# Layer norms image by image, with the deviation on 128 partitions and a bf16 spread of three parts

**Trace summary.** One profiled execution on the slowest core, in us unless ns is written; L12 is line 12 of the kernel. 1 busy time (PEld: TensorE's weight loads), 2 busy tenths in 40 slices (PEclk: granted clock), 3 DMA queues, 4 the chain that ended last, 5 costly groups with the idle time before them and its releaser, 6 DMA issues. The chain is left out here.

```text
span 3214.3 us, 126718 instructions
## 1 busy us (share of the span) xinstructions
PE 3002.3 (93%) x50228; PEld 2287.5 (71%) x50228; DVE 2526.3 (79%) x12073; ACT 1753.0 (55%) x5562; POOL 1056.6 (33%) x2518
## 2 busy tenths in 40 slices
PE   6799999999957989999999999999999999789987
PEld 2366665666513339999999999999999999455654
DVE  5699999999854767878777778888888888598772
ACT  2599999999803144444444444444444444344443
POOL 2378787787600012222222222222222222000000
PEclk9899999999968985555555555555555555689999
DMA  2223233233230000000000000000000000000000
GB/s 63 94 92 117 92 116 117 92 117 117 62 89 20 3 9 4 4 4 4 4 4 4 4 4 4 4 4 4 4 4 4 4 4 4 1 1 1 1 6 15
DMA packets 48216, 104.72 MB, mean 33 GB/s; under 512 B 11305, under 2 KB 18793, under 8 KB 47692
## 3 DMA queue, kind: packets, MB, share of 16 engines
q1 hardware_dynamic: 32796, 45.53, 5.0%
q0 software_dynamic: 13824, 50.34, 4.3%
q10 hardware_dynamic: 1072, 1.60, 0.2%
HBM read 84.06 MB, written 13.37 MB: 30 GB/s over the span
## 5 line engine op out<-in xcount | busy, mean ns | idle before, releaser
L556 PE MATMUL g_zr<-g_hp,g_wp 97*128 97x4 f16 x24576 | 1075.1, 171 | 3.1 <-DVE g_hp L606 3.1
L556 PEld LDWEIGHTS g_zr<-g_hp,g_wp 97*128 97x128 f16 x24576 | 949.5, 108 | 83.9 <-DVE g_hp L606 4.6
L644 ACT ACTIVATE g_e<-g_n 96x8 f32<-96x8 f32 x2048 | 357.7, 175 | 561.2 <-DVE g_n L593 561.2
L606 DVE TENSOR_TENSOR_SCAN g_hp<-g_gates,g_e 96x16 f16<-96x16 f32 x2048 | 383.7, 187 | 266.2 <-ACT g_e L644 180.6
L534 PE MATMUL g_zr<-s_inner,g_wi 96*128 96x64 bf16 (+1 forms) x6144 | 571.2, 234 | 3.2 <-DVE g_hs L583 3.2
L641 ACT ACTIVATE g_gates<-g_zr 96x16 f32<-96x16 f32 x2048 | 401.6, 196 | 237.5 <-PE g_zr L556 236.1
L563 PE MATMUL g_n<-g_hp,g_wp 97*128 97x8 f16 x8192 | 520.2, 174 | 0.0
L914 DVE CUSTOM_DVE_ANT_0 a_negated<-a_scores,a_mask 128x1024 f32<-128x1024 f32 x384 | 468.3, 1220 | 59.1 <-PE a_scores L832 57.7
L940 ACT ACTIVATE a_probs<-a_negated,a_negmax 128x1024 f32<-128x1024 f32 x384 | 442.4, 1152 | 18.3 <-DVE a_negmax L914 8.7
L593 DVE TENSOR_TENSOR_SCAN g_n<-g_gates,g_n 96x24 f32<-96x24 f32 x2048 | 424.3, 207 | 7.7 <-ACT g_gates L641 7.7
L862 PEld LDWEIGHTS a_turned<-a_ident,a_probs 128*128 128x128 f32 x3072 | 357.8, 141 | 93.6 <-ACT a_probs L940 3.5
(11 more groups left out here) (310 smaller groups left out, 3480.1 us busy)
## 6 DMA issues: line engine op xcount, KB each, us to landing
a_mask<-in_L_mask POOLq DMA_DIRECT2D x96, 512.0 KB, 5.4
a_k<-k_rows SPq DMA_DIRECT2D x96, 144.0 KB
a_q<-q_rows SPq DMA_DIRECT2D x96, 72.0 KB
o_parts<-a_o_sb SPq DMA_DIRECT2D x384, 18.0 KB
o_part<-o_parts SPq DMA_DIRECT2D x32, 192.0 KB
q_rows<-r_parts SPq DMA_DIRECT2D x12, 192.0 KB
k_rows<-r_parts SPq DMA_DIRECT2D x4, 576.0 KB, 3.6
out_x<-x SPq DMA_DIRECT2D x4, 384.0 KB, 3.0
```

Of the source, the lines that this page charges most:

```text
L556: mm = pe.matmul(zr_bank[u, k][:, 1 - g, d, :, at], wp[0:97, part, (2 * u + d) * NG + g, :], hp[u][0:97, d * NB:(d + 1) * NB, e], start=False,
L606: ve.tensor_tensor_scan(flat(hp[u][0:C]), keep, flat(e1[u][:, :, :]), 0.0, ALU.mult, ALU.subtract).then_inc(h1_ok[u], 1)
L644: act.activation(e1[u][:, :, 0], tn[u, k][:, :, 2], ACT.Tanh, scale=to_tanh).then_inc(n_and_zh[u], 1)
```

**Timings so far.**

- time, median of 3 runs: 3214.84 us (3214.58 to 3222.49)
- time of the profiled execution: 3216.37 us
- its span in the profile: 3214.3 us
- mean granted TensorE clock: 0.721
- PE busy: 3002.3 us, 93%
- DVE (VectorE) busy: 2526.3 us, 79%
- ACT (ScalarE) busy: 1753.0 us, 55%
- POOL (GpSimd) busy: 1056.6 us, 33%

**Task.**

```
def layer_norm(x, g, b):
    m = x.mean(-1, keepdims=True)
    v = ((x - m) ** 2).mean(-1, keepdims=True)
    return (x - m) / jnp.sqrt(v + LN_EPS) * g + b

# block 0
x = x + dwconv3x3(x)
x = x + out_w(attention(layer_norm(x)) + lepe)          # layer norm 1: r_ln1
x = x + fc2(dwconv3x3(gelu(fc1(layer_norm(x)))))        # layer norm 2: o_ln2
# block 1: four gated recurrences over the 1024 positions
x = x + w_out(bigru(w_in(layer_norm(x))) * silu(gate))  # layer norm 3: s_ln
# blocks 2 and 3: EMA scans over rows and columns, with layer norms of their own
```

**Modification.**

`layernorm` takes one source and works image by image. The variance product puts the deviations of an image on 128 partitions x 128, in four copies of 32 rows. Root and reciprocal are taken there. VectorE splits the reciprocal into three bf16 parts (rows 0 to 63, 64 to 95 and 96 to 127), and a bf16 product with a matrix of zeros and ones adds them and spreads them over 96 partitions. The constant matrices (`collect`, `spread`, `chosen`) are made once, in the block that loads x, and not in a block ahead of it; the EMA layers use the same ones, so the third norm no longer makes them. The scaling of EMA weights moves from the third norm to the block behind it, and the scan matrices move from there to the start of `gru_phase`. The tiles of the feed forward's hidden layer are allocated earlier, and the second norm's output lies in one of them. A table load for Sqrt is asked for at the head of each norm. The diff, cut:

```diff
@@ -92,110 +92,150 @@
             padded[:, :, inner, 0:width], padded[:, :, inner, columns - width:columns]]
-def layernorm(nc, tag, srcs, dsts, gains, biases, means, eps, beside=None, extra=None):
-    n = len(srcs)
+def layernorm(nc, tag, src, dst, gain, bias, means, eps, beside=None, extra=None):
     average, collect, spread = means
-    tiles = N // BANK
+    blocks = L // 128
     with ExitStack() as ctx:
         sem = lambda name: ctx.enter_context(semaphore(nc, f"{tag}_{name}"))
-        squares = [ctx.enter_context(nc.sbuf_tensor(f"{tag}_squares{h}", [C, 2, L], F)) for h in range(n)]
-        deviation = ctx.enter_context(nc.sbuf_tensor(f"{tag}_deviation", [tiles, BANK], F))
-        inverse = ctx.enter_context(nc.sbuf_tensor(f"{tag}_inverse", [C, BANK], F))
+        sb = lambda name, shape, dt=F: ctx.enter_context(nc.sbuf_tensor(f"{tag}_{name}", shape, dt))
+        squares = [sb(f"squares{i}", [C, L]) for i in range(2)]
+        deviation = [sb(f"deviation{i}", [128, 128]) for i in range(2)]
+        inverse = [sb(f"inverse{i}", [128, 128]) for i in range(2)]
+        parts = [sb(f"parts{i}", [128, 128], BF) for i in range(2)]
         mean = [ctx.enter_context(nc.psum_tensor(f"{tag}_mean{i}", [C, L], F)) for i in range(2)]
...
+        factor = ctx.enter_context(nc.psum_tensor(f"{tag}_factor", [C, L], F))
+        var = ctx.enter_context(nc.psum_tensor(f"{tag}_var", [128, BANK], F))
+        mean_ok, centered, squared, var_ok, rooted, inverted, split, spread_ok, scaled = map(
+            sem, ("mean", "centered", "squared", "var", "rooted", "inverted", "split", "spread", "scaled"))
         block = ctx.enter_context(nc.Block())
+        if beside:
+            block.gpsimd(beside)
         if extra:
             block.sync(extra.loads)
...
+            block.gpsimd(extra.constants)
         @block.tensor
         def _(pe):
...
+            def average_of(b):
+                if b >= 2:
+                    pe.wait_ge(centered, b - 1)
+                for k in range(2):
+                    mm = pe.matmul(mean[b % 2][:, k * BANK:(k + 1) * BANK], average,
+                                   src[:, b * L + k * BANK:b * L + (k + 1) * BANK], start=True, stop=True)
+                mm.then_inc(mean_ok, 1)
+            def variance_of(b):
+                pe.wait_ge(squared, b + 1)
+                if b:
+                    pe.wait_ge(rooted, b)
+                for j in range(blocks):
+                    mm = pe.matmul(var[:, 0:128], collect[:, j, :, :].rearrange("p a b -> p (a b)"),
+                                   squares[b % 2][:, j * 128:(j + 1) * 128], start=(j == 0), stop=(j == blocks - 1))
+                mm.then_inc(var_ok, 1)
+            def spread_out(b):
+                pe.wait_ge(split, 4 * (b + 1))
+                if b:
+                    pe.wait_ge(scaled, b)
+                for j in range(blocks):
+                    mm = pe.matmul(factor[:, j * 128:(j + 1) * 128], spread[:, j, 0:C], parts[b % 2][:, :],
+                                   start=(j % 4 == 0), stop=True, skip_group_check=True)
+                mm.then_inc(spread_ok, 1)
+            average_of(0)
+            average_of(1)
+            average_of(2)
+            variance_of(0)
+            variance_of(1)
+            spread_out(0)
+            average_of(3)
+            variance_of(2)
+            spread_out(1)
+            variance_of(3)
+            spread_out(2)
             if extra:
                 extra.fold(pe)
...
+            spread_out(3)
             if extra:
                 extra.centre_biases(pe)
         @block.vector
         def _(ve):
...
+            def centre(b):
                 ve.wait_ge(mean_ok, b + 1)
...
+                ve.tensor_tensor(dst[:, cols(b)], src[:, cols(b)], mean[b % 2][:, :], ALU.subtract).then_inc(centered, 1)
+            def invert(b):
+                inv, to = inverse[b % 2], parts[b % 2]
+                ve.wait_ge(rooted, b + 1)
+                ve.reciprocal(inv[:, :], deviation[b % 2][:, :]).then_inc(inverted, 1)
+                ve.wait_ge(inverted, b + 1)
+                ve.tensor_scalar(to[:, :], inv[:, :], 1.0, None, ALU.mult).then_inc(split, 1)
+                ve.wait_ge(split, 4 * b + 1)
+                ve.tensor_tensor(inv[64:128, :], inv[64:128, :], to[64:128, :], ALU.subtract).then_inc(split, 1)
+                ve.wait_ge(split, 4 * b + 2)
+                ve.tensor_scalar(to[64:128, :], inv[64:128, :], 1.0, None, ALU.mult).then_inc(split, 1)
+                ve.wait_ge(split, 4 * b + 3)
+                ve.tensor_tensor(to[96:128, :], inv[96:128, :], to[96:128, :], ALU.subtract).then_inc(split, 1)
+            def scale(b):
+                ve.wait_ge(spread_ok, b + 1)
+                ve.scalar_tensor_tensor(dst[:, cols(b)], dst[:, cols(b)], gain, factor[:, :], ALU.mult,
+                                        ALU.mult).then_inc(scaled, 1)
+            centre(0)
+            centre(1)
+            centre(2)
+            invert(0)
+            invert(1)
+            scale(0)
+            centre(3)
+            invert(2)
+            scale(1)
+            invert(3)
+            scale(2)
             if extra:
                 extra.add_folded(ve)
...
+            scale(3)
             if extra:
                 extra.take_biases(ve)
         @block.scalar
         def _(act):
...
+            def square(b):
+                act.wait_ge(centered, b + 1)
                 if b >= 2:
...
+                    act.wait_ge(var_ok, b - 1)
+                act.activation(squares[b % 2][:, :], dst[:, cols(b)], ACT.Square).then_inc(squared, 1)
+            def root(b):
+                act.wait_ge(var_ok, b + 1)
+                if b >= 2:
+                    act.wait_ge(inverted, b - 1)
+                act.activation(deviation[b % 2][:, :], var[:, 0:128], ACT.Sqrt, bias=eps).then_inc(rooted, 1)
+            def shift(b):
+                act.wait_ge(scaled, b + 1)
+                act.activation(dst[:, cols(b)], dst[:, cols(b)], ACT.Identity, bias=bias)
+            act.preload_act_table(ACT.Sqrt)
+            square(0)
+            square(1)
+            root(0)
+            square(2)
+            root(1)
+            shift(0)
+            square(3)
+            root(2)
+            shift(1)
+            root(3)
+            shift(2)
+            shift(3)
 def project(nc, tag, sources, weight, tiles, rows, finish, engine):
...
@@ -586,6 +626,8 @@
                 ve.sem_inc(y_ok[u], 1)
+            ema.scan_matrices(ve)
             def before_n(u, k, t, s):
@@ -960,39 +1002,41 @@
         x = ctx.enter_context(nc.sbuf_tensor("x", [C, N], F))
-        eps5 = ctx.enter_context(nc.sbuf_tensor("eps5", [C, 1], F))
-        eps6 = ctx.enter_context(nc.sbuf_tensor("eps6", [C, 1], F))
-        average = {w: ctx.enter_context(nc.sbuf_tensor(f"average{w}", [C, C], F)) for w in (C, 2 * C)}
-        collect = {w: ctx.enter_context(nc.sbuf_tensor(f"collect{w}", [C, 8, 8], F)) for w in (C, 2 * C)}
-        spread = ctx.enter_context(nc.sbuf_tensor("spread", [C, 8, C], F))
-        with semaphore(nc, "zeroed") as zeroed, nc.Block() as block:
-            @block.gpsimd
-            def _(po):
-                po.memset(eps5[:, :], 1e-5)
-                po.memset(eps6[:, :], 1e-6)
-                for w in (C, 2 * C):
-                    po.memset(average[w][:, :], 1.0 / w)
-                    po.memset(collect[w][:, :, :], 0.0)
-                po.memset(spread[:, :, :], 0.0).then_inc(zeroed, 1)
-                po.wait_ge(zeroed, 1)
-                for w in (C, 2 * C):
-                    po.affine_select(out=collect[w][:, :, :], in_=collect[w][:, :, :], compare_op=ALU.not_equal,
-                                     fill=1.0 / w, base=0, pattern=[[1, 8], [-1, 8]], channel_multiplier=0)
-                po.affine_select(out=spread[:, :, :], in_=spread[:, :, :], compare_op=ALU.not_equal, fill=1.0,
-                                 base=0, pattern=[[-1, 8], [0, C]], channel_multiplier=1)
+        eps5 = ctx.enter_context(nc.sbuf_tensor("eps5", [128, 1], F))
+        eps6 = ctx.enter_context(nc.sbuf_tensor("eps6", [128, 1], F))
+        average = ctx.enter_context(nc.sbuf_tensor("average", [C, C], F))
+        collect = ctx.enter_context(nc.sbuf_tensor("collect", [C, 8, 4, 32], F))
+        spread = ctx.enter_context(nc.sbuf_tensor("spread", [128, 8, 128], BF))
+        chosen = ctx.enter_context(nc.sbuf_tensor("chosen", [128, 8], F))
+        def constants(po, ready, chosen_ok):
+            po.memset(eps5[:, :], 1e-5)
+            po.memset(eps6[:, :], 1e-6)
+            po.memset(average[:, :], 1.0 / C)
+            po.memset(collect[:, :, :, :], 0.0).then_inc(ready, 1)
+            po.memset(chosen[:, :], 0.0).then_inc(ready, 1)
+            po.wait_ge(ready, 2)
+            po.affine_select(out=collect[:, :, :, :], in_=collect[:, :, :, :], compare_op=ALU.not_equal, fill=1.0 / C,
+                             base=0, pattern=[[1, 8], [0, 4], [-1, 32]], channel_multiplier=0)
```

(85 more changed lines are left out.)

77 lines of the change are left out of this document (19 added, 58 removed).

**Estimate beforehand.** The prediction took the three layer norms as serial chains through TensorE, VectorE and ScalarE on the path. Saving 23 us there and 2 us at the start, 3214.8 - 25 = 3190 us, range 3182 to 3201.

**After the run.** The kernel needs nearly the same time, 0.3% less.

On the chip of the first comparison the changed kernel took 3206.73 us (median of 8 runs, 3203.45 to 3209.23), the kernel before 3214.99 us (8 runs): a ratio of 0.997, 95% interval 0.9959 to 0.9981, 8.3 us or 0.26% less. Two later comparisons of the same pair gave 0.9959 (0.9944 to 0.9973) and 0.9933 (0.9913 to 0.9952, 4 runs of the changed kernel). That is 8.3, 9.4 and 19.2 us less. It is faster, by a third to three quarters of the 25 us that were forecast, and with 3206.73 us above the range of 3182 to 3201 us.

A forecast was written before the change was run, and what follows sets the result against it.

The forecast's parts named there:

- the 25 us that were forecast: Whole kernel: 23 us saved in the three layer norms and 2 us at the start, 3214.8 to 3190 us.
- 34.8 us as the length of each of the three norms before: Old layer norms: the third takes 34.8 us, from first mean product at 1122.76 to last shift at 1157.47.
- in the new program order: New layer norm: operations placed at EMA-layer durations; last shift near 26.5 us, or 27.7 with the folded biases.
- the folded biases: Third norm: TensorE folds the EMA layers' biases ahead of the last spread, putting the last shift near 27.7 us.
- 23 in the sum: Three layer norms: about 8 us saved twice and 7 us once, 23 us.
- The durations carried over from the EMA layers: New norm: reciprocal 0.94 us, spread 0.7 and variance 2.2 per image, four splitting operations about 0.25 each.
- The start: Load of x: asked for about 3 us earlier without the GpSimd block; ScalarE's spread copy gives one back, 2 us saved.
- The moved weight scaling and scan matrices: Work moved to later blocks: runs beside work of TensorE and ScalarE, priced at nothing.
- The way to the other side: Recurrence, 1024 dependent steps: each 30 ns longer would return 31 us, giving 3221 us; chance of slower 0.03.

**Why the prediction was wrong.**

The direction was right; the size was 25 us forecast and 8.3 measured (9 to 19 in the later comparisons). The main cause is in the layer norm itself: ScalarE's own program order holds the root behind work that is not needed yet, and the forecast of a norm's length has no such wait. With that order changed and nothing else, the three norms fell by 8.3 us from 90.1 to 81.8. That kernel took 3191.1 us, next to the 3190 forecast for the change as it was, but by luck: in its trace the recurrence and the stage behind it, whose code it leaves alone, were 8.6 us shorter than in the mean of the changed kernel's traces.

1. The prediction took 34.8 us as the length of each of the three norms before. That is the third call's length (34.7 by its own rows). From first mean product to last shift the first took 31.5 and the second 32.5 in the same trace. Three times 34.8 is 5.7 us more than the 98.7 us that were there: one call was read for three. The third was longer because its first products ran in part at the half clock (5.34 us for what took 3.65 in the first norm), because its root waited 1.0 us behind a copy for the EMA layers, and because its spread products took 9.91 us instead of 8.80. In two later traces of the same kernel the three took 102.2 and 101.9 us, so that this error is 5.7 us against the first trace and 3.5 in the mean of three.

2. It placed the new operations, by their own durations, "in the new program order". Its points up to the first split are near: first variance at 9.6 us, first root at 10, first split at 12, measured in the third norm at 8.9, 9.2 and 11.4 (in the first norm at 7.2, 7.6 and 9.7). The step that failed comes behind them: from the first split at 12 us to the last split at 22.6 it gave 10.6 us, and 13.4 were measured in the third norm and 13.5 in the first. ScalarE's program has the first shift and the fourth square ahead of the third root, and the second shift ahead of the fourth; in the third norm the third root waited 1.8 us with its input ready, the fourth 0.9 us. With the roots first the same stretch took 10.8 us in the third norm and 11.6 in the first. How the forecast got its 10.6 us is not on record, but that is the length of the stretch without the wait. A smaller error lies at the end: from the last split to the last shift 3.9 us were forecast (5.1 with the folded biases) and 5.0 and 6.1 measured. There the last spread waited for the scaling that frees its buffer; with buffers of their own for the last two spreads the first norm lost another 0.7 us. In all three norms the last shift came at 28.3, 29.9 and 30.9 instead of 26.5, 26.5 and 27.7, 8.3 us too late. With the roots first it came at 26.3, 27.2 and 26.7 us: 80.2 us in all, against the 80.7 forecast. How close these are is partly luck, for in the first norm a first split 2.3 us earlier than forecast makes up for 2.1 us behind it. Points 1 and 2 together, 5.7 and 8.3 us, are the whole miss on the norms, 23.7 us forecast (23 in the sum) and 9.7 measured in the first pair of traces.

3. The half clock, which the prediction did not price in the new norm, was there in two places. Behind the wait for the third root (the fourth variance took 3.5 us in the third norm and 3.7 in the first, instead of 2.0) it cost almost nothing: with TensorE kept at work by two products whose results nobody reads, the fourth variance took 2.0 us and the first norm kept its 28.6; only the third, which has 5.2 us of folded biases on that clock, lost 1.0 us. With the roots first the third norm's biases were back at 2.8 us, and part of its 4.1 us of gain is that clock. At the norm's start it cost its full length: the first twelve product records took 5.36, 7.06 or 8.75 us, and the second norm 29.2, 30.9 or 32.6 to 33.2. The kernel before has this as well (5.34 us instead of 3.65 for eight records in its second and third norm), so that it is no part of the difference.

4. The durations carried over from the EMA layers were right: reciprocal 0.95 us, spread 0.65, variance 1.95, splits 1.03 in all (forecast 0.25 each, a figure that the rows beside the prediction do not show). But the bf16 parts themselves gained little: with an fp32 spread and no splits the three norms took 90.2 us against 90.1, in one trace in which the third norm started 1.7 us faster by its clock. What the new norm gains, 9.4 us by putting the old function back, comes mostly from working image by image and from a reciprocal of 0.95 us on 128 partitions in the place of one of 3.34 on 8; these two were not tried apart. The table load at the head of the norm, which the old function has behind its last square, gains nothing in the first two calls: there the load was done before the variance was.

5. The start was forecast at 2 us and gave 2.7; with the constants ahead of the load again the first norm began 4.3 us later.

6. The moved weight scaling and scan matrices were priced at nothing. The scan matrices cost nothing where they are: they are done 2.35 us before the recurrence needs VectorE, and back in the input projection they made it 4.1 us longer. The scaling costs 8.7 us where it is, held by GpSimd's clearing of a buffer: moved behind the first image, it left an input projection of 32.9 us instead of 41.6. The kernel before already lost about as much there, with the scan matrices' operations in the same place (a group of three of them stood 7.45 us; the stage took 41.0 us), so that the price of the move as such was 0.6 us, near the forecast and less than the 1.5 us by which this stage differs between traces of unchanged code.

7. The way to the other side, a recurrence 30 ns a step slower, did not come. The recurrence was 1558.0 to 1561.2 us in three traces of the changed kernel and 1558.0 to 1558.5 in three of the kernel before, 3 us at most where 31 would have been needed.

Of the gap between the touched stages (15.3 us less in the mean of three traces) and the span (12.3 us less), 1.5 us is in the attention, in all three traces, and 1.7 us in the recurrence, in two of three. Neither has changed code, and the cause of both is open. The time itself went down by less on the first chip, 8.3 us; its runs spread over 5.8 us.

**What to carry to other kernels.**

When a new order of work is priced by placing operations at the time when their input is ready, place them on each engine in program order too: an engine that does its list in turn holds a ready root behind a shift nobody waits for. Put what releases another engine first and what only finishes an item last; here that was worth 8.3 us for four moved lines, nearly as much as the new algorithm. Read the length of every call before multiplying one by three. And compare like clock with like: a norm was 1.7 us longer or shorter by the clock of its first products alone. When an operation on VectorE takes ten times its length, look for what GpSimd does at its end.

**What was not expected of the hardware.**

A clearing of 2 x 8448 bf16 elements on GpSimd takes 7.25 us and holds `TENSOR_SCALAR` on VectorE for all of it (7.27 us for an operation of 0.31 us), while a subtraction that reads PSUM and SBUF runs beside it in 1.22 us, and two with both inputs in SBUF in 2.42 us (2.36 with GpSimd idle).

A falling clock can be free or cost all it takes, within one norm: of 1.7 us of half clock in the fourth variance (3.71 us against 2.02) nothing reached the end of the first norm, while 1.7 us in the first mean products (7.06 us against 5.36) made the second norm 1.7 us longer (30.9 against 29.2).

The stage behind the recurrence, whose code no variant touches, took 65.0 to 65.4 us in three traces, all of one chip, and 69.4 to 70.7 in the others. In a slower one the granted clock fell for a stretch inside it: 0.70 and 0.50 in two successive 10 us of the changed kernel, 1.00 and 0.83 at the same place of a faster trace. The work of the recurrence runs at 528 or 532 products in 100 us at the same granted clock of 0.50. Both are larger than some terms of the sum, which is why single terms were read from stages and not from times.
